# Reordering one pipelined attention step, with a doubled sine product and the next layer's input written by DMA

### Which function is being tuned?

```python
# DEPTH, HEADS, DIM_HEAD, WINDOW = 6, 16, 64, 32
def shift_tokens(t):                       # upper half of the features comes from the token before
    a, s = jnp.split(t, 2, -1)
    s = jnp.pad(s, ((0, 0), (1, 0), (0, 0)))[:, :-1]
    return jnp.concatenate([a, s], -1)

def attn_layer(x, Wqkv, qs, ksc, Wo):
    q, k, v = heads(x @ Wqkv)
    q, k = l2norm(q) * qs, l2norm(k) * ksc
    q = q * cos * scale + rotate_half(q) * sin * scale
    k = k * cos / scale + rotate_half(k) * sin / scale
    out = local_attention(q, k, v)         # each window of 32 queries sees its own and the last window
    return out.transpose(0, 2, 1, 3).reshape(b, n, INNER) @ Wo

def ffn_layer(x, g, bln, W1, b1, W2, b2):
    a, gate = jnp.split(layernorm(x) * g @ W1 + b1, 2, -1)
    return a * gelu(gate) @ W2 + b2

for i in range(DEPTH):
    x = attn_layer(shift_tokens(x), Wqkv[i], q_scale[i], k_scale[i], Wo[i]) + x
    x = ffn_layer(shift_tokens(x), ln_g[i], ln_b[i], W1[i], b1[i], W2[i], b2[i]) + x
```

### Which lines change?

On TensorE, the values and probabilities (into the bank PX) come ahead of the transposes of q and k, and the outputs' matmuls come ahead of the scores' matmuls; in the tail step the transposes keep their old place. ScalarE copies values ahead of q and k, and copies the outputs ahead of the squares. The sine product R2 gets a second buffer, and VectorE's wait for GpSimd's sum moves from before the sine product to before the product that reads the sum. The last down projection goes to bank 0 instead of bank 7, so the tail's outputs no longer wait for it to be read; the projection into bank 0 one step later does. The 40 copies of the next layer's input are replaced by two DMAs per batch and layer, issued three steps after the feed-forward's first step, with the weights of the next layer behind them.

```diff
@@ -402,9 +403,9 @@
             XSb = (XS, XS1)
             XBf = XB[:, :, :].rearrange("p c n -> p (c n)")
             VX = XB[:, :, 0:256].rearrange("p c (j n) -> p c j n", j=CB)
-            COSk, SINk, R1k = (COSL, COSL1), (SINL, SINL1), (R1, R1B)
+            COSk, SINk, R1k, R2k = (COSL, COSL1), (SINL, SINL1), (R1, R1B), (R2, R2B)
             SINs = [t[:, :, :].rearrange("p t (g v d) -> p t g v d", v=2, d=DH // 2) for t in SINk]
-            R2s = R2[:, :, :].rearrange("p j (g v d) -> p j g v d", v=2, d=DH // 2)
+            R2s = [t[:, :, :].rearrange("p j (g v d) -> p j g v d", v=2, d=DH // 2) for t in R2k]
             RRg = RR[:, :, :].rearrange("p j (g d) -> p (j g) d", d=DH)
             QKg = [QK[:, k, :, :, :].rearrange("p j k (h d) -> p (j k h) d", d=DH) for k in range(2)]
             SLOT = PAIRS * CH
...
@@ -514,7 +512,7 @@
             GL = [BIG[:, k * HALF:(k + 1) * HALF] for k in range(2)]
             HB = BIG[:, 2 * HALF:2 * HALF + 3 * S].rearrange("p (j s) -> p j s", j=3)
             GU = [(PS[:, 6, :], PS[:, 7, :]), (PS[:, 3, :], PS[:, 4, :])]
-            WOUT, TOKS, FEAT, DOWN = (2, 5), (3, 5), (4, 2), (5, 7)
+            WOUT, TOKS, FEAT, DOWN = (2, 5), (3, 5), (4, 2), (5, 0)
 
             def tokens_of(h):
 
...
@@ -533,11 +531,14 @@
                         sp.dma_start(QKS[:, :, :], src.rearrange("p o k n -> p (o k) n"))\
                             .then_inc(qks_dma.sem, 16)
 
+                    def shift_out(b):
+                        sp.dma_start(XSb[b][0:D // 2, :], XT[0:D // 2, b, :]).then_inc(xs_dma.sem, 16)
+                        sp.dma_start(XSb[b][D // 2:P, 1:S], XT[D // 2:P, b, 0:S - 1]).then_inc(xs_dma.sem, 16)
+
                     load_layer(0)
                     if LAYERS > 1:
                         load_scales(1)
                     sp.sem_inc(wq_in.sem, PAIRS)
-                    sp.sem_inc(xs_in.sem, 4)
                     for g in range(-1, TOTAL + 3):
...
@@ -569,11 +570,13 @@
                             if g // (B * SLOT) < LAYERS - 1:
                                 sp.wait_ge(qks_dma.sem, qks_dma.take(16))
                                 sp.sem_inc(qks_in.sem, 1)
-                        ffn = feed_forward_at(g)
-                        if ffn and ffn[1] == B - 1 and ffn[0] + 1 < LAYERS:
-                            sp.wait_ge(ffn_sp.sem, ffn_sp.take())
-                            load_layer(ffn[0] + 1)
-                    for f in (wq_dma, v_in, vs_dma, qks_free, layer_dma, qks_dma, ffn_sp):
+                        done = feed_forward_at(g - 3)
+                        if done and done[0] + 1 < LAYERS:
+                            sp.wait_ge(xo_in.sem, NH * (g // SLOT))
+                            shift_out(done[1])
+                            if done[1] == B - 1:
+                                load_layer(done[0] + 1)
+                    for f in (wq_dma, v_in, vs_dma, qks_free, layer_dma, qks_dma):
...
@@ -582,8 +585,10 @@
                         l, b, pair, c = where(m)
                         if m > 1:
                             pe.wait_ge(rot_in.sem, m - 1)
-                        if m > 0 and m % SLOT == 0:
-                            pe.wait_ge(xs_in.sem, xs_in.take(4))
+                        if m > SLOT and m % SLOT == 6:
+                            pe.wait_ge(xo_in.sem, xo_in.take(NH))
+                        if l > 0 and m % SLOT == 0:
+                            pe.wait_ge(xs_dma.sem, xs_dma.take(32))
                         if b == 0 and c == 0:
                             pe.wait_ge(wq_in.sem, wq_in.take())
                         for j in range(CB):
@@ -666,32 +671,42 @@
                                                      feed_forward_at(g - 1))
                         if there(g + 3) and not tail:
                             project_qk(g + 3)
-                        if there(g):
-                            pe.wait_ge(qk_in.sem, qk_in.take())
-                            for k in range(2):
+                        def qk_to_features():
+                            if there(g):
+                                pe.wait_ge(qk_in.sem, qk_in.take())
+                                for k in range(2):
+                                    for j in range(CB):
+                                        tr = nc.tensor.transpose(TQ[:, (2 * k + j) * P:(2 * k + j + 1) * P],
+                                                                 QK[:, g % 2, j, k, :], ident[:, :])
+                                tr.then_inc(qkt_ps.sem, 1)
+
+                        def values_and_probabilities():
+                            if tail:
+                                pe.wait_ge(gelu_free.sem, gelu_free.peek(2))
+                            if probs:
+                                pe.wait_ge(vs_in.sem, vs_in.take())
+                                pe.wait_ge(pn_in.sem, pn_in.take())
+                                for h in range(2):
+                                    last = nc.tensor.transpose(
+                                        PX[:, 256 + h * P:256 + (h + 1) * P],
+                                        PB[:, g % 2, 2 * h:2 * h + 2, :].rearrange("p t k -> p (t k)"),
+                                        ident[:, :])
+                            if values:
+                                l, b, pair, c = where(g + 1)
                                 for j in range(CB):
-                                    tr = nc.tensor.transpose(TQ[:, (2 * k + j) * P:(2 * k + j + 1) * P],
-                                                             QK[:, g % 2, j, k, :], ident[:, :])
-                            tr.then_inc(qkt_ps.sem, 1)
+                                    t0 = (CB * c + j) * P
+                                    last = nc.tensor.matmul(PX[:, j * P:(j + 1) * P], XSb[b][:, t0:t0 + P],
+                                                            WQ[:, pair * 384 + 256:(pair + 1) * 384],
+                                                            start=True, stop=True)
+                            if values or probs:
+                                last.then_inc(vp_ps.sem, 1)
+
                         if tail:
-                            pe.wait_ge(gelu_free.sem, gelu_free.peek(2))
-                        if probs:
-                            pe.wait_ge(vs_in.sem, vs_in.take())
-                            pe.wait_ge(pn_in.sem, pn_in.take())
-                            for h in range(2):
-                                last = nc.tensor.transpose(
-                                    PX[:, 256 + h * P:256 + (h + 1) * P],
-                                    PB[:, g % 2, 2 * h:2 * h + 2, :].rearrange("p t k -> p (t k)"),
-                                    ident[:, :])
-                        if values:
-                            l, b, pair, c = where(g + 1)
-                            for j in range(CB):
-                                t0 = (CB * c + j) * P
-                                last = nc.tensor.matmul(PX[:, j * P:(j + 1) * P], XSb[b][:, t0:t0 + P],
-                                                        WQ[:, pair * 384 + 256:(pair + 1) * 384],
-                                                        start=True, stop=True)
-                        if values or probs:
-                            last.then_inc(vp_ps.sem, 1)
+                            qk_to_features()
+                            values_and_probabilities()
+                        else:
+                            values_and_probabilities()
+                            qk_to_features()
                         if tail:
                             down(1)
                         if there(g):
...
@@ -703,26 +718,10 @@
                                     SC[:, h, 0:P], identb[:, :],
                                     bandmask[:, 0 if c == 0 else 1, :, :].rearrange("p t k -> p (t k)"),
                                     start=True, stop=False)
-                        if there(g):
-                            c = g % CH
-                            pe.wait_ge(qkt_in.sem, qkt_in.take())
-                            for t in range(2):
-                                for w in range(4):
-                                    for h in range(2):
-                                        rows = slice(DH * h, DH * h + DH)
-                                        t0 = window_start(c, w, t)
-                                        mm = nc.tensor.matmul(
-                                            SC[WIN * w:WIN * w + WIN, h, DH * t:DH * t + DH],
-                                            QKT[rows, 0, WIN + t0:2 * WIN + t0],
-                                            QKT[rows, 1, t0:t0 + 2 * WIN],
-                                            start=False, stop=t == 1)
-                            mm.then_inc(sc_in.sem, 1)
                         if values or probs:
                             pe.wait_ge(vp_in.sem, vp_in.take())
                         if values:
                             pe.sem_inc(v_in.sem, 1)
```

(79 more changed lines are left out.)

### What does the profiler show before the change?

How to read it: one execution, slowest core, us unless ns; L and a number is a source line. 1 busy time by engine, 2 the same in 40 slices (tenths; PEclk the granted TensorE clock), 3 DMA queues, 4 the chain that set the end, 5 groups by cost and what they waited for, 6 DMA issues and landing times. The chain is left out here.

```text
span 2397.2 us, 81172 instructions
## 1 busy us (share of the span) xinstructions
PE 1998.2 (83%) x33532; PEld 1487.1 (62%) x33532; DVE 1799.2 (75%) x3984; ACT 1509.4 (63%) x5193; POOL 1241.7 (52%) x869
## 2 busy tenths in 40 slices
PE   5549999999999999999999999999999964763377
PEld 2337767577685776857767577675776732432255
DVE  4669879688796987969879698796977836685754
ACT  2238768587785877858778587785877823451122
POOL 1138757477573775837757377673765701221000
PEclk8679999999999999999999999999999986885699
DMA  2011111111111111111111111111110100001000
GB/s 96 0 36 39 33 31 47 43 44 33 31 51 42 43 31 33 49 42 43 31 33 52 38 44 30 33 53 38 39 31 27 38 3 12 1 0 54 0 0 17
DMA packets 86557, 80.34 MB, mean 34 GB/s; under 512 B 15040, under 2 KB 82624, under 8 KB 85568
## 3 DMA queue, kind: packets, MB, share of 16 engines
q1 hardware_dynamic: 86208, 75.37, 10.9%
HBM read 25.51 MB, written 1.05 MB: 11 GB/s over the span
## 5 line engine op out<-in xcount | busy, mean ns | idle before, releaser
L1009 POOL TENSOR_TENSOR RN<-N,minus_half 128x8 f32<-128x8 f32 x384 | 632.5, 1647 | 181.7 <-DVE N L936 181.7
L834 ACT ACTIVATE PB<-PS,NMX 128x64 f32<-128x64 f32 x1536 | 458.8, 317 | 1.0 <-DVE NMX L958 0.3
L591 PE MATMUL PS<-WQ,XS 128*128 128x256 f32 x1536 | 434.6, 406 | 15.3 <-SPq L539 12.7
L834 ACT ACTIVATION_READ_ACCUMULATOR PB<-PS,NMX 128x1 f32 x1536 | 325.5, 212 | 0.0
L1004 POOL TENSOR_TENSOR RR<-R1B,R 128x512 f32<-128x512 f32 x192 | 244.7, 1275 | 147.7 <-DVE QK L967 147.7
L1004 POOL TENSOR_TENSOR RR<-R 128x512 f32<-128x512 f32 x192 | 244.7, 1274 | 137.2 <-DVE QK L967 137.2
L736 PE MATMUL PS<-XB,VS 64*64 64x32 f32 x6144 | 212.4, 223 | 107.4 <-ACT XB L817 99.1
L591 PEld LDWEIGHTS PS<-WQ,XS 128*128 128x128 f32 x1536 | 261.3, 190 | 52.1 <-SPq L539 13.0
L736 PEld LDWEIGHTS PS<-XB,VS 64*64 64x64 f32 x6144 | 180.3, 133 | 158.8 <-issue 148.8
L967 DVE SCALAR_TENSOR_TENSOR QK<-RN,RR 128x512 f32<-128x512 f32 x384 | 261.7, 682 | 0.0
L824 ACT ACTIVATE BIG<-PS 128x256 f32<-128x256 f32 x384 | 147.2, 383 | 180.1 <-PE PS L736 180.1
(11 more groups left out here) (213 smaller groups left out, 3641.6 us busy)
## 6 DMA issues: line engine op xcount, KB each, us to landing
VS<-XB SPq DMA_DIRECT2D x384, 96.0 KB, 2.1
VS<-XB SPq DMA_DIRECT2D x288, 32.0 KB, 2.0
WQ<-in_wqkv SPq DMA_DIRECT2D x40, 192.0 KB, 2.4
WO<-in_wo SPq DMA_DIRECT2D x6, 512.0 KB, 3.8
BIG<-in_wgu SPq DMA_DIRECT2D x1, 2048.0 KB, 8.8
W<-in_w SPq DMA_DIRECT2D x6, 341.0 KB, 4.1
WQ<-in_wqkv SPq DMA_DIRECT2D x1, 1536.0 KB, 12.0
QKS<-in_qks SPq DMA_DIRECT2D x6, 256.0 KB, 3.4
```

The source lines that it names most:

```text
L591: mm = nc.tensor.matmul(PQ[:, m % 2, j * 256:(j + 1) * 256], XSb[b][:, t0:t0 + P], WQ[:, pair * 384:pair * 384 + 256], start=True, stop=True)
L834: ex = nc.scalar.activation(PB[:, g % 2, u, :], SC[:, h, DH * t:DH * t + DH], ACT.Exp, bias=NMX[:, u:u + 1], accum_out=PSUMS[:, g % 2, u:u ...
L1009: nc.gpsimd.tensor_tensor(RN[:, g % 2, :], N2[:, g % 2, :], minus_half[:, :], ALU.pow)
```

### How long did it take before?

| What | Value |
|---|---|
| Time, median of 3 runs | 2404.41 us (2404.14 to 2408.71) |
| The profiled execution: time, span | 2399.0 us, 2397.2 us |
| PE busy (the whole span) | 1998.2 us (83%) |
| DVE, ACT, POOL busy (the whole span) | 1799.2, 1509.4, 1241.7 us |
| One step away from feed-forwards (copy of q and k to the next copy of q and k, 1003.25 to 1006.86) | 3.61 us |
| PE idle before the outputs' first matmuls (L736), all steps | 107.4 us, 99.1 of it released by the copy of values (L817) |
| Copies of the next layer's input | 20 on ACT (L760) of 0.627 us, 20 on DVE (L905) of 0.419 us |
| Granted TensorE clock, 300 to 1900 us | 1.00 |

### Did it help?

About level: a run takes 0.46% less time than it did.

The changed kernel takes 2394.01 us (median of 8 runs, 2388.66 to 2400.20) against 2404.89 us for the kernel before beside it (2402.21 to 2408.71): a ratio of 0.9954, 95% interval 0.9943 to 0.9965. That is 10.9 us faster, half of the 21 us forecast. The profiled execution took 2394.71 us, its span is 2392.9 us (2397.2 before).

The account below looks back on a forecast made before the run. The prediction took a 3.61 us step loop through ScalarE and TensorE as the bound away from feed-forwards. Gains of 7 + 12.5 + 2.5 = 22 us took 2404 to about 2382 us; it stated 2383 us, range 2340 to 2413.

Parts of the forecast that it names:

- The loop of a step: Away from feed-forwards: outputs, scores, maxima and exponentials close the loop at 3.61 us; 0.02 us x 350 steps, 7 us saved.
- the 98 us that TensorE's idle time promised: TensorE's 0.28 us idle per step over about 350 steps, if filled by transposing q and k; not counted as gain.
- the other terms: Within a step: values' copy to outputs 0.74 us, outputs 0.60 us, scores' start to maxima 0.58 us.
- ScalarE's copies of the next layer's input: At the feed-forwards: two copies of 0.63 us leave the loop after ten of them, 12.5 us gained.
- The tail's earlier maxima: In twelve tails outputs skip waiting for the last addition; maxima come about 0.2 us earlier, 2.5 us gained.
- the DMA queue was taken as free: The new input DMAs have most of a batch's 32 steps to land; no cost was counted.
- The strongest counter-case: New four-engine loop 0.10 us per step longer: costs 35 us, less 15 from feed-forwards, 2424 us; chance of slower 0.17.

### Why was the prediction right in direction and too large in gain?

**The measured outcome.** The changed kernel is 10.9 us faster (medians 2394.0 against 2404.9 us). The two traces lie 4.3 us apart, as the profiled execution of the kernel before was below its median, and show where the time went. Eleven feed-forwards with the five steps behind them became 1.8 us shorter each, 19.8 us in all, and the 3.61 us step became 0.04 us shorter; but the second batches became 17.8 us longer (559.2 to 577.0 us). In those of the first five layers TensorE stands still in front of the transposes of probabilities until SP, the engine that issues the DMAs, reports the shifted values. This is shown by one edit: with SP's wait for the next layer's weights moved one chunk later, and all else as in the changed kernel, the time fell to 2375.9 us, the second batches to 556.4 us, and TensorE's waits for shifted values between 300 and 1900 us fell from 15 (26.4 us) to 3 (3.1 us). The same edit in the kernel before moved it only from 2404.9 to 2401.5 us.

**The number.** That 2394 us lies in the stated range of 2340 to 2413 us says little, as the range is wide and two errors partly cancel: the gains came out somewhat larger than forecast (the six layers gave 25 us, 1752.8 to 1727.5 us, in the trace with the reload's wait moved, where 22 us had been summed up), and a loss that was in no term took more than that back.

**The loop of a step: right, its gain undersized.** The prediction refused the 98 us that TensorE's idle time promised and said that the wait would move to scores, maxima and exponentials, since with the scores behind the outputs the maxima close the loop. It did: VectorE, which had waited for scores ahead of its maxima in 20 steps between 300 and 1900 us, does so in 344 of the changed kernel, 156 us in all; the first exponential starts 0.03 to 0.04 us behind the end of the maxima, where 0.73 us of slack had lain; and TensorE still idles 0.24 us before the outputs. The sum was set at 3.61 us, of which 0.02 us was counted as saved; the median step measured 3.57 us, 0.04 us less than before. In the timeline of one step the exponentials took 1.17 instead of 1.19 us, and maxima with the handoff to them 0.46 us where 0.43 and an estimated 0.07 had been set; the other terms held within 0.01 us each. Over the 311 intervals away from feed-forwards 0.04 us would be 13 us, where 7 us had been set; with the reload's wait moved, these intervals gave 5 us (1122.3 to 1117.0 us), as a few of them were still longer.

**The feed-forwards: the copies right, the tail too small.** 12.5 us were forecast from ScalarE's copies of the next layer's input. The four steps behind each of the eleven tails gave 12.5 us in all (171.6 to 159.1 us), and 12.8 us in the kernel that had only the doubled sine product, the DMAs and the other bank; the two steps in which a copy of 0.63 us had stood fell from 4.3 to 3.6 us each, and the next two gave a little back. The tail's earlier maxima were set at 2.5 us. The feed-forward and its tail step gave 7.3 us (437.8 to 430.5 us), and 6.9 us in that other kernel. What part of this is the bank and what the copies that VectorE no longer makes there was not separated. The doubled sine product and the other bank were not run by themselves; with the reload's wait moved, the kernel with these parts and the old order held 3.61 us per step, so neither lengthens a step.

**The step that failed: the DMA queue was taken as free.** The prediction asked whether the new DMAs would land in time for their reader, and they did. It did not ask what else goes through the same engine in order. SP issues a chunk's two copies of values, waits for them, and signals: in one stretch of the changed kernel's trace 2.6 us when they land quickly, 4.1 and 4.2 us when one doesn't. In the second batches of the first five layers a reload of weights in every fourth chunk added 2.56 us of standing still. In the kernel before, SP was already over-full there: from the seventh chunk of a batch to the 29th it issued them 3.82 us apart on average against 3.61 us per step, and the lead, the time from SP's signal to the transposes that need it, shrank from 6.3 to 2.0 us. That was just enough, for this kernel shows no wait for shifted values; with the reload's wait moved the chunks follow 3.64 us apart there and 5.0 us are left. The change spent that lead in several ways. With the new order alone the second batches grew by 9 us, although each undisturbed step was shorter, and the kernel took 2408.7 us, as long as before (ratio 1.0013, interval 0.9997 to 1.0030). With all but the new order they grew by 18 us and the kernel took 2397.8 us (ratio to the kernel before beside it 0.9957, interval 0.9941 to 0.9973); with the reload's wait moved this same kernel took 2382.0 us (0.9918, 0.9893 to 0.9944). Adding only DMAs of the input's size to the kernel before made the second batches 4 us longer. The two parts grew them by 9 and by 18 us alone and by 18 us together, not by 27: they draw on the same lead, which is a reading of these sums.

The strongest counter-case was a loop 0.10 us per step longer because of the handoffs. No term of the loop became longer by more than 0.01 us; the extra time came from SP, which stood in none of its terms. Without the queue's delay the forecast of 2383 us would have erred on the other side: 2375.9 us.

In "Rules for kernel authors" of its page "DMA: Bandwidth & Descriptors" the Trainium skill advises to issue a DMA early, compute, and wait on its semaphore late. The runs agree for an engine that only issues DMAs as well: its early wait for weights that are needed a layer later cost 18 us in the changed kernel (2394.0 to 2375.9 us).

**What stays open.** Of the 18 us that the second batches lost without the new order, the two DMAs of the input by themselves explain 4. The traces point to the shorter restart behind a feed-forward for most of the rest: ahead of these DMAs SP's lead is 5.0 us there against 7.0 us in the kernel before, and the DMAs take about 1.3 us more. No run changed the restart by itself. Nor was it settled why copies of values landed late more often with the new order, and how much of its loss is due to that.

### What carries over to other kernels?

When a step gets shorter, check every engine that has a fixed amount of work per step, the DMA-issuing one too: it has no busy time in the page, so its fill is read from the distance of its issues, from how the time between its signals and their use shrinks, and from who waits for them. If an in-order queue signals one transfer and also waits for another that nobody needs yet, move that second wait back first. And before counting an idle time as gain, follow the chain in the new order once round; what had slack (here scores, maxima, exponentials) may close the loop at almost the old length.

### What did the runs show of the hardware?

Small copies within the on-chip buffer did not land after one time but in two groups: of the 288 copies of 32 KB (the second of a chunk) in the changed kernel, 133 landed within 2.25 us and 130 took over 2.75 us, 72 of them 3.0 to 3.5 us. In the three kernels with the new order 130 to 157 of them took over 2.75 us, in four with the old order 88 to 98; the cause was not looked for. ScalarE's copy of 128 x 512 has a duration of 0.61 us in the trace of the changed kernel, but the next instruction, with nothing to wait for, starts 0.49 us behind its start (1003.95 and 1004.44).
